# Regrouped warming transposes, a third x block clipped one at a time and turned behind the first group, and the scale of group 0 one step earlier

### What is the reference?

```python
# layer 0: quantised graph convolution
w_norm = (weight - mean(weight)) / std(weight, ddof=1)
weight_q = weight_quant(w_norm, wgt_alpha, 3 bits)       # integers -7..7 times a step
xq = round(min(x / act_alpha, 1) * 15)                   # integers
support = relu(xq @ weight_int * act_delta * wgt_delta)
support_q = round(min(support / act_alpha2, 1) * 15)
x = layernorm(x + (adj / sf) @ support_q * sf * support_delta)
# layer 1: normalised adjacency
A = (adj + adj.T) / 2 + I;  d = rowsum(A) ** -0.5
x = layernorm(x + adj @ (d[:, None] * A * d) @ x)
```

### Which lines change?

VectorE takes the two parameter operations from between the weight's statistics to behind them, and TensorE's first transposes become 22 ahead of the parameter product and 9 behind it, where they were 12 and 17. Block 2 of x is clipped alone, between the last two weight chunks; block 3 alone, behind the low part of block 1; blocks 4 and 5 ahead of the low part of block 2. TensorE turns block 2 behind the first `times_w` and no longer inside it, block 3 inside the second, block 4 behind the second. The scale of group 0 is worked out in step 11 of the loop, where it was in step 12. In groups 1 and 2 the steps of most of the turns move by one to three, none past the last step of before.

```diff
             for c in range(FC):
-                if c == FC // 2:
-                    dve.wait_ge(par_all, 1)
-                    nc.vector.tensor_scalar(parb[:, :], ps[:, TB + 1, 0:4], 1.0, None, ALU.mult).then_inc(par_step, 1)
-                    dve.wait_ge(par_step, 1)
-                    nc.vector.reciprocal(pinv[:, :], parb[:, :]).then_inc(par_step, 1)
                 dve.wait_ge(ld_w[c], 16)
                 nc.vector.bn_stats(wbn[:, c, :], wr[:, c, :]).then_inc(w_stat, 1)
             dve.wait_ge(w_stat, FC)
             nc.vector.bn_aggr(wst[:, 0:2], wbn[:, :, :].rearrange("p c s -> p (c s)")).then_inc(w_mom, 1)
+
+            dve.wait_ge(par_all, 1)
+            nc.vector.tensor_scalar(parb[:, :], ps[:, TB + 1, 0:4], 1.0, None, ALU.mult).then_inc(par_step, 1)
+            dve.wait_ge(par_step, 1)
+            nc.vector.reciprocal(pinv[:, :], parb[:, :]).then_inc(par_step, 1)
...
             level_w(2)
+            clip_x(2, 1)
             scale_w(3)
             level_w(3)
             x_lo(1)
-            clip_x(2, 2)
+            clip_x(3, 1)
             factors()
+            clip_x(4, 2)
             x_lo(2)
-            clip_x(4, 2)
...
-                if b == 12:
+                if b == 11:
                     scales(0)
...
-            keep_warm(12)
+            keep_warm(22)
...
             nc.tensor.matmul(ps[:, TB + 1, 0:4], ones, par[:, :], start=True, stop=True).then_inc(par_all, 1)
-            keep_warm(17)
+            keep_warm(9)
...
                     if c == FC // 2:
-                        if b == 0:
-                            turn_x(2)
-                        elif b + 3 < NB:
+                        if b == 1:
+                            turn_x(3)
+                        elif b > 1 and b + 3 < NB:
                             turn_x(b + 3)
...
                 times_w(b)
-                if b == 0:
-                    turn_x(3)
+                if b < 2:
+                    turn_x(2 * b + 2)
...
-            group(1, places([20, 24, 29, 32, 35, 37, 40, 42, 44, 46, 48, 50, 52, 54, 56, 58]))
-            group(2, places([12, 17, 23, 26, 29, 31, 33, 36, 38, 40, 43, 45, 47, 50, 52, 54]))
+            group(1, places([20, 24, 27, 30, 33, 36, 38, 41, 43, 45, 48, 50, 52, 54, 56, 58]))
+            group(2, places([12, 17, 25, 28, 30, 33, 35, 37, 40, 42, 44, 46, 48, 50, 52, 54]))
```

### What does the profiler show before the change?

One profiled execution on the slowest core, in us unless ns is written; L12 is line 12 of the kernel. 1 busy time (PEld: TensorE's weight loads), 2 busy tenths in 40 slices (PEclk: granted clock), 3 DMA queues, 4 the chain that ended last, 5 costly groups with the idle time before them and its releaser, 6 DMA issues.

```text
span 532.5 us, 6719 instructions
## 1 busy us (share of the span) xinstructions
PE 520.6 (98%) x2616; PEld 273.8 (51%) x2616; DVE 313.4 (59%) x468; ACT 195.1 (37%) x361; POOL 96.5 (18%) x185
## 2 busy tenths in 40 slices
PE   8799999999999999999999999999999999999996
PEld 7687756566565444444444444444444444444444
DVE  4798687988798664889979878842031211121122
ACT  3588786888784324323333324211011010000000
POOL 2454100435336464000000000000011010010001
PEclk9999999999999999999999999999999999999999
DMA  8900362959635642332332232303022112112111
GB/s 286 404 21 1 86 270 79 345 172 310 223 100 201 213 159 101 118 119 89 109 118 98 100 115 83 120 0 119 0 80 79 41 47 73 40 41 78 41 39 39
DMA packets 27239, 63.34 MB, mean 119 GB/s; under 512 B 2632, under 2 KB 2888, under 8 KB 27080
## 3 DMA queue, kind: packets, MB, share of 16 engines
q1 hardware_dynamic: 24816, 55.45, 30.7%
q0 software_dynamic: 2240, 7.34, 3.6%
q10 hardware_dynamic: 152, 0.13, 0.1%
HBM read 50.33 MB, written 11.53 MB: 116 GB/s over the span
## 4 chain that ended last, share of the span: by engine, by line
PE 59%; DVE 0%; ACT 0%; POOLq 0%; DVEq 0%; issue 0%; POOL 0%
PE ps L1083 31%; PE ps L1060 28%; DVE bb L729 0%; ACT bb L472 0%; POOLq L49 0%; DVE x1t L890 0%; DVE lnb L880 0%; DVEq L49 0%; DVE bst L883 0%; DVE mv L885 0%; POOL rv L387 0%
## 5 line engine op out<-in xcount | busy, mean ns | idle before, releaser
L1060 PE MATMUL ps<-nat,bb 128*128 128x512 f16 x768 | 166.1, 379 | 0.4 <-DVE bb L729 0.4
L1060 PEld LDWEIGHTS ps<-nat,bb 128*128 128x128 f16 x768 | 75.1, 98 | 91.2 <-DVE bb L729 0.9
L697 DVE SCALAR_TENSOR_TENSOR lnb<-ps,c,lnb 128x512 f32<-128x512 f32 x31 | 23.1, 746 | 130.6 <-PE ps L1083 130.3
L990 PE MATMUL ps<-q_u,at_hi 128*128 128x512 f16 x256 | 97.0, 379 | 0.0
L990 PE MATMUL ps<-q_u,at_lo 128*128 128x512 f16 x256 | 97.0, 379 | 0.0
L440 ACT ACTIVATE x1t<-lnb,rv 128x512 f32<-128x512 f32 x31 | 25.1, 811 | 173.7 <-POOL rv L360 173.7
L472 ACT ACTIVATE bb<-sa,dk 128x512 f16<-128x512 f32 x64 | 43.9, 716 | 101.9 <-DVE sa L713 57.0
L1083 PE MATMUL ps<-q_u,at_hi 128*128 128x512 f16 (+2 forms) x272 | 76.7, 366 | 0.0
L1083 PE MATMUL ps<-nat,at_hi 128*128 128x512 f16 (+2 forms) x272 | 76.7, 366 | 0.0
L729 DVE SCALAR_TENSOR_TENSOR bb<-sa,dk,bb 128x512 f16<-128x512 f32 x64 | 47.1, 763 | 32.1 <-ACT bb L472 31.8
L353 POOL TENSOR_TENSOR rv<-mv,cst 128x1 f32<-128x1 f32 x15 | 2.8, 188 | 291.2 <-DVE mv L702 291.2
(11 more groups left out here) (105 smaller groups left out, 481.5 us busy)
## 6 DMA issues: line engine op xcount, KB each, us to landing
nat<-in_adj_dram SPq DMA_DIRECT2D x32, 512.0 KB, 7.8
sa<-in_adj_dram SPq DMA_DIRECT2D x32, 512.0 KB, 3.6
lnb<-in_x_dram SPq DMA_DIRECT2D x16, 256.0 KB, 3.1
x_scratch<-x1t POOLq DMA_DIRECT2D x16, 256.0 KB, 2.8
lnb<-x_scratch SPq DMA_DIRECT2D x16, 256.0 KB, 2.7
out_dram<-x1t SPq DMA_DIRECT2D x15, 256.0 KB, 2.0
at_hi<-in_x_dram SPq DMA_DIRECT2D x3, 1024.0 KB, 13.2
z_scratch<-bb POOLq DMA_DIRECT2D x12, 256.0 KB, 4.0
```

The costliest lines, as they stand in the source:

```text
L697: nc.vector.scalar_tensor_tensor(out=ts[:, i, :], in0=src, scalar=scale, in1=xe[:, i, :], op0=ALU.mult, op1=ALU.add).then_inc(freed, 1)
L990: mm = nc.tensor.matmul(ps[:, m % J, :], a[:, k, m * P:(m + 1) * P], q_sb[:, k, :], start=(k == 0 and a is at_hi), stop=(k == NB - 1 and a ...
L1060: mm = nc.tensor.matmul(ps[:, u_bank(i), :], bb[:, n % 2, a, kk, j * P:(j + 1) * P], z[:, k, t, :], start=(k == 0 and a + t == 0), stop=(k ...
```

### How fast was the old version?

| | before |
|---|---|
| median of 3 runs | 532.91 us (532.79 to 535.67) |
| time of the profiled execution | 534.4 us |
| its span in the trace | 532.5 us |
| granted TensorE clock over the span | 1.0 |
| TensorE matmul busy | 520.6 us (98%) |
| VectorE busy | 313.4 us (59%) |
| ScalarE busy | 195.1 us (37%) |
| GpSimd busy | 96.5 us (18%) |
| DMA bytes | 63.34 MB, 119 GB/s on average |

### What happened to the run time?

New time over old: 0.9935, so faster.

The changed kernel takes 530.32 us (median of 6 runs, 529.27 to 530.71), beside 533.13 us (median of 6, 532.79 to 535.67) for the kernel before: a ratio of 0.9935 with a 95% interval of 0.9914 to 0.9957. The profiled execution took 530.59 us; its span is 528.5 us, 4.0 less than before. The medians differ by 2.8 us only: the execution of the kernel before that was profiled took 534.4 us, 1.3 above that kernel's median, so marks of the two traces show a little more than the kernels gain on average.

A forecast was written before the change was run, and what follows sets the result against it. TensorE was taken to set the end, its matmuls filling 98% of the span. Gains of 2.2, 0.7 and 0.6 us summed to 3.5 us, giving 529.4 us, range 528.2 to 531.3.

The forecast's parts named there:

- the x part: Inside the first product with the weight: removing TensorE's wait for block 2's transposes was to give 2.2 us.
- the warming: Early transposes: an unbroken first piece might start the weight's mean product 0.8 us sooner; two chances in three, priced 0.6 us.
- the delay of the last weight chunk: In the first product with the weight: the clip put ahead delays its last chunk by about half of 0.74 us.
- the second product and the turns of blocks 3 and 4: Behind block 2's turn, expected by 18.5 us: these were to be through by 21.2 us.
- two later turns: Turns of x after block 2's transposes, said to idle another 0.9 us together.
- The scale one step earlier: Turn of group 0 that idles 0.7 us for the scale: working it out earlier should hide it, 0.7 us.
- The moved steps of groups 1 and 2: Steps of the turns in groups 1 and 2: said only to swap work, given no price.
- The feared other side: Moved turns wait for next groups' scales and rows, 1 to 2 us each; 534 us, slower given chance 0.03.

### Why was the prediction right, and which terms were off?

The forecast was 529.4 us, faster by 3.5 in a range of 528.2 to 531.3; the changed kernel took 530.32 us, with a ratio to the kernel before of 0.9935. The reasons held, two of the three terms were mis-sized, and one cause was not foreseen. That the sum came out near owes something to luck: between the two traces the x part gave 0.7 us less than forecast, the warming 0.6 more, and 0.4 came from where no gain was forecast.

**The main cause is the x part.** Before, TensorE idled about 2 us inside the first product with the weight, because block 2 was turned there while VectorE clipped it, together with block 3, only behind all weight chunks. Turning it behind the first product lets the other weight chunks go first. With this part alone undone the kernel took 532.79 us in place of 530.32 (not measured side by side; the kernel before took 534.2 beside the one and 533.13 beside the other), and its trace shows the wait of 2.03 us again.

The forecast priced it at 2.2 us; the traces of the two kernels give 1.5, counted from the start of the first product to the turn of block 5 (8.97 us before, 7.45 after). Two steps were mis-sized. The larger is the delay of the last weight chunk, which the forecast put at half of the 0.74 us that the clip of two blocks took. The clip of one block takes 0.48 us, since halving the columns does not halve it, and it releases GpSimd's rounding just when VectorE levels the chunk, which then takes 0.72 us in place of 0.43. TensorE waits 0.81 us for the chunk. With the clip moved behind the chunk, and nothing else changed, the wait was gone, the levelling took 0.43 us again, the third product started 0.7 us sooner behind the first, and the kernel took 529.30 us. That experiment moves the clip and the rounding it sets off together; but the longer levelling goes with the rounding and not with the clip, since in the kernel before the levelling of the first chunk, with no clip directly ahead of it, took 0.73 us beside GpSimd's rounding of two other blocks. The GPSIMD Engine Reference of the Trainium skill (section 1, Specifications) says that GpSimd shares its SBUF interfaces with VectorE and contends with some forms of VectorE instructions; the 0.72 us beside GpSimd's rounding and the 0.43 without it agree, though no run here shows whether this instruction is of such a form.

The smaller step comes behind it: for the second product and the turns of blocks 3 and 4 the forecast allowed 2.7 us, and the trace has 3.0 (17.65 to 20.63). The third product needs the PSUM bank that ScalarE reads out for the first (0.68 us from 19.80), and ScalarE first splits block 3; TensorE pauses some 0.2 us for it. With the clip moved behind the chunk the pause is the same.

One row was misread as well. Of the 2.9 us that the turns of x waited for GpSimd, the forecast gave 0.9 to two later turns. One of the two is the turn of block 0, ahead of the first product, and its 0.40 us are still there after the change; the later one waited 0.47. The sum does not rest on the 0.9, since it went by when the products are through.

**The idle time cost twice, which the forecast did not see.** In the execution with the x part undone that was profiled, the granted clock behind the 2.03 us wait was 0.50, the lower of the two levels, from 17.4 to 20.4 us: four transposes took 1.09 us in place of 0.66, four matmuls of the product 2.06 in place of 1.2. That is 0.8 us on top of the wait, by the marks from the first product to the turn of block 5 (9.73 us, where the kernel before took 8.97). Filling the wait with 13 transposes that nobody reads kept the clock at 1.00 and brought the kernel from 532.79 to 531.51 us, though the block was turned no sooner behind the first product. It does not happen in every execution: the one profiled of the kernel before had the same wait and a clock of 1.00, so the forecast could not read it there. A mean granted clock of 0.996 or less, which none of 29 executions had in which the block is turned behind the first product, stood beside 13 of 29 executions of the kernel before and seven of ten with the x part undone. The page "TensorE: Matmul & The Clock Gate" of the Trainium skill (section "Loop structure matters more than you think") says that a long wait for DMA between matmuls lets TensorE go cold; the trace of the kernel with the x part undone agrees, at 0.50 behind 2.03 us of waiting for GpSimd, and the trace of the kernel before, at 1.00 behind 2.04 us, does not.

**The warming gave 1.2 us between the two traces; the forecast had 0.6**, as two chances in three of 0.8 (which would be 0.53). Before, all 29 early transposes took 0.23 us each, with an idle time of 0.41 behind the first 12. After, the 22 took 0.225 each and the 9 behind them 0.166. The product that sums the weight's mean, on which the 0.8 was reckoned, came 0.95 us sooner (8.08 for 9.03); the rest is that this product and the next small one ran faster themselves. The four transposes between the two took 0.63 us in all where they had taken 1.09, but that gained nothing, since TensorE then waited 0.26 us for VectorE. With the 31 split 12 and 19 the idle time of 0.39 was back, the 19 took 0.226 each, and the first product started at 15.59 in place of 14.18. Split 16 and 15, without a break, the 15 took 0.123 each, and it started at 13.59. The granted clock's record reads 1.00 from the first row on; the pace has to be read from the durations here, 0.23 and 0.126, a factor of 1.8, near that between 1.2 and 2.4 GHz. But the break is not all: three of seven executions split 12 and 19 had spans of 527.7 to 528.0, as short as the changed kernel's (527.5 to 528.9), against 529.5 to 530.5 for the rest. Over those seven the mean span is 529.1, over the six of the changed kernel 528.3, so the split is worth about 0.8 us on average. What decides it in a single execution stays open. The page "TensorE: Matmul & The Clock Gate" of the Trainium skill (section "What's actually happening") says that the number of slow products at the start varies from run to run; the traces agree, with 4.16 to 4.96 us for the same 22 transposes.

**The scale one step earlier was priced at 0.7 us** and gave 0.9 between the marks; with it back in its old place TensorE waited 0.68 us again, the stretch between the same marks took 34.0 us in place of 33.1, and the kernel took 531.22 us, 0.9 more. This term was right.

**The moved steps of groups 1 and 2 were given no price.** From the first product with the adjacency to the end another 0.4 us went. Before, TensorE waited 0.53 us ahead of the small product for the scale of the last group and 0.39 inside the products with the normalised adjacency; after, both are gone, and 0.34 us at a turn is new. That the moved steps did this is only argued; it was not tried. For the 0.39 it is even unlikely: the two kernels with the x part undone have the moved steps too, and wait 0.3 and 0.4 us there.

**The feared other side**, that the moved turns wait for scales and rows of later groups at 1 to 2 us each and the kernel takes 534 us, did not come: the only new wait behind the products with the weight is that 0.34 us.

### What carries over to other kernels?

Where an engine that bounds the kernel waits in its own order for a slow chain, first move the waiting piece behind work that is ready, here the transposes behind the first product, and then look at what the earlier start of that chain pushes back or slows down: the clip of 0.48 us ahead of the weight chunk brought a wait of 0.81, and the kernel with that clip moved behind the chunk took 529.30 us in place of 530.32. A wait of TensorE of some 2 us in its early stage should be priced with a chance of half the clock behind it as well; a few transposes that nobody reads, placed in the wait, test that cheaply. Terms under a microsecond are better read from marks that both traces have than from times, since the six executions of the changed kernel lie up to 1.4 us apart and those of the kernel before up to 2.9.

### What did the runs show of the hardware that was not expected?

An idle time of 2.03 us was followed by 3 us at a granted clock of 0.50 in one trace, and by none in another with an idle time of 2.04 us. The start of the short transposes varied between executions of the same head: 22 transposes took 4.96 us in the changed kernel and 4.16 with the scale moved back. A VectorE operation over 128x512 f32 with two constants took 0.72 to 0.73 us beside GpSimd's rounding and 0.41 to 0.43 without it.
